# A decoder block on one core: queries of the cross-attention made feature-major, squares summed on PE, context products in pairs

### What is the reference?

```python
q = (hidden_states @ Wq).reshape(B, Sq, H, D)          # 16 heads of 128
k = (encoder_hidden_states @ Wk).reshape(B, Skv, H, D)
v = (encoder_hidden_states @ Wv).reshape(B, Skv, H, D)
q = rmsnorm(q, gq)                                      # over the 128 features of a head
k = rmsnorm(k, gk)
scores = jnp.einsum('bqhd,bkhd->bhqk', q, k) * scale
attn = jax.nn.softmax(scores, axis=-1)
out = jnp.einsum('bhqk,bkhd->bqhd', attn, v)
return out.reshape(B, Sq, H * D) @ Wo
```

### What was edited?

- The queries of a quarter are made feature-major at once: for each of its four heads, 128 columns of `xwq` are the stationary operand and the 128 tokens of `x1t` stream past (line 628 of the changed kernel). `qtok`, its transposes and `qjunk` are gone. ACT copies the quarter to `qt` (`q_copy`) and squares it to `qsq` (`q_square`), 512 columns each.
- `square_sums` sums the squares over the features on PE: a stationary operand of 32 columns with a single one in it sends head `t` of a quarter to column group `t` (32 output rows), and the column of the one says which quarter of the two it is. Two quarters make a half, copied by ACT to `qsum`. `sums_by_token` turns both halves into token-major with two small products against picked columns of the identity matrix; ACT copies the 16 columns to `qraw_ss`. POOL's `rq` now waits for that.
- PE's order in an iteration is new: the third quarter stands ahead of the weight transposes, the wo product ahead of the context products, these stand in two pairs, and the scores in two halves with the gate and up products and one of the square sums between them. The tables of the shared buffers follow.
- DVE adds the wo product right behind the down product's scaling, into a row of its own (`rw`), and finishes its norm before the gate and up pieces. The product with the silu moves behind the three score operations. On POOL the root for the wo row moves ahead of `rq`.

The code of the queries and of the sums, and of the order on PE:

```diff
-                    pe.wait_ge(sem("q_evac"), n - 1)
-                for k in range(KT):
-                    last = mm(bank(n % 2), x1t[:, (i % 2) * D + k * P:(i % 2) * D + (k + 1) * P],
-                              xwq[qn][:, k * BANK:(k + 1) * BANK], start=k == 0, stop=k == KT - 1)
+                    pe.wait_ge(sem("q_copied"), n - 1)
+                    pe.wait_ge(sem("q_squared"), n - 1)
+                for t in range(4):
+                    for k in range(KT):
+                        last = mm(bank(n % 2, P, t * P), xwq[qn][:, k * BANK + t * P:k * BANK + (t + 1) * P],
+                                  x1t[:, (i % 2) * D + k * P:(i % 2) * D + (k + 1) * P], start=k == 0, stop=k == KT - 1)
...
+            def square_sums(i, half):
+                bk = open_tp("qsum", i, half)
+                for j in range(2):
+                    n = 4 * i + 2 * half + j
+                    pe.wait_ge(sem("q_squared"), n + 1)
+                    for t in range(4):
+                        last = mm(ps[32 * t:32 * t + 32, bk * BANK:bk * BANK + P], onehot[:, 31 - j:63 - j],
+                                  qsq[:, j * BANK + t * P:j * BANK + (t + 1) * P], start=j == 0, stop=j == 1)
+                last.then_inc(sem("tp_done"), 1)
+
+            def sums_by_token(i):
+                pe.wait_ge(sem("tp_evac"), tp_of[("qsum", i, 1)] + 1)
+                bk = open_tp("qss", i)
+                pick = ident[:, :].rearrange("p (t r) -> p r t", t=4)[:, 0:2, :]
+                for half in range(2):
+                    last = mm(bank(bk, XH // 2, half * XH // 2), qsum[:, half * P:(half + 1) * P], pick, start=True, stop=True)
+                last.then_inc(sem("tp_done"), 1)
...
-            turns += [("cp", i - 1, n, "act") for n in range(2)] * prev
             turns += [("wo", i + 2, 0, "dve")] * nxt2
-            turns += [("cp", i - 1, n, "act") for n in range(2, 4)] * prev
+            turns += [("cp", i - 1, n, "act") for n in range(4)] * prev
...
-            tps += [("qt", i, 0), ("qt", i, 1), ("qt", i, 2)] * cur
+            tps += [("qsum", i, 0)] * cur
             tps += [("xqt", i - 2, 0)] * last2
-            tps += [("qt", i, 3)] * cur
+            tps += [("qsum", i, 1), ("qss", i, 0)] * cur
```

On ACT:

```diff
-                for t in range(4):
-                    h = qn * 4 + t
-                    A(qjunk[:, t * P:(t + 1) * P], bank(n % 2, P, t * P), ACT.Square, accum_out=qraw_ss[:, h:h + 1])
-                A(qtok[:, (n % 2) * BANK:(n % 2 + 1) * BANK], bank(n % 2), ACT.Copy).then_inc(sem("q_evac"), 1)
+                A(qt[:, qn * BANK:(qn + 1) * BANK], bank(n % 2), ACT.Copy).then_inc(sem("q_copied"), 1)
...
+                A(qsq[:, (n % 2) * BANK:(n % 2 + 1) * BANK], bank(n % 2), ACT.Square).then_inc(sem("q_squared"), 1)
```

More of the change, by code:

```diff
@@ L190, in decoder_block @@
         x1t = place("x1t", 2 * KT * P)
-        qtok = place("qtok", 2 * BANK)
-        qjunk = place("qjunk", BANK)
+        qsq = place("qsq", 2 * BANK)
+        qsum = place("qsum", 2 * P)
+        rw = place("rw", D)
         assert cursor[0] <= at_of["xwk"]
@@ L634, in open_tp @@
                 return 2 + n % 2
-            def q_transpose(i, n):
-                pe.wait_ge(sem("q_evac"), 4 * i + n + 1)
-                bk = open_tp("qt", i, n)
-                for t in range(4):
-                    last = nc.tensor.transpose(bank(bk, P, t * P), qtok[:, (n % 2) * BANK + t * P:(n % 2) * BANK + (t + 1) * P], ident[:, :])
+            def square_sums(i, half):
[13 more added lines that the diff above has]
+                    last = mm(bank(bk, XH // 2, half * XH // 2), qsum[:, half * P:(half + 1) * P], pick, start=True, stop=True)
                 last.then_inc(sem("tp_done"), 1)
@@ L650, in p_transpose, with scores @@
                     last.then_inc(sem("tp_done"), 1)
-            def scores(i):
-                pe.wait_ge(sem("tp_evac"), tp_of[("qt", i, 3)] + 1)
+            def scores(i, heads):
+                pe.wait_ge(sem("q_copied"), 4 * i + 1 + heads[-1] // 4)
                 if i >= 1:
                     pe.wait_ge(sem("s_read"), i)
-                for h in range(XH):
+                for h in heads:
                     for b2 in range(2):
@@ L660, in scores @@
                                   kt[:, (i * XH + h) * P + b2 * T:(i * XH + h) * P + (b2 + 1) * T], start=True, stop=True)
-                last.then_inc(sem("sc_done"), 1)
+                if h == XH - 1:
+                    last.then_inc(sem("sc_done"), 1)
             def context_sum(i, n):
@@ L740, in _ @@
                     q_quarter(i, 0)
+                    q_quarter(i, 1)
                 if last3:
@@ L749, in _ @@
                 if cur:
-                    q_quarter(i, 2)
-                    q_transpose(i, 0)
+                    square_sums(i, 0)
+                if nxt2:
+                    ttt_out(i + 2)
                 if prev:
@@ L766, in _ @@
                 if prev:
+                    context_sum(i - 1, 2)
                     context_sum(i - 1, 3)
+                if cur:
+                    scores(i, range(0, 8))
                 if last2:
@@ L774, in _ @@
                 if cur:
-                    scores(i)
+                    scores(i, range(8, XH))
+                    sums_by_token(i)
                 if prev:
@@ L961, in freed, with q_copy, q_square, q_quarter @@
                 ins.then_inc(sem("turn_act"), 1)
-            def q_quarter(i, qn):
+            def q_copy(i, qn):
                 n = 4 * i + qn
                 act.wait_ge(sem("q_done"), n + 1)
-                if n >= 1:
-                    act.wait_ge(sem("q_evac"), n)
-                if n >= 2:
-                    j, m = (i, qn - 2) if qn >= 2 else (i - 1, qn + 2)
-                    act.wait_ge(sem("tp_done"), tp_of[("qt", j, m)] + 1)
-                if qn == 0 and i >= 1:
-                    act.wait_ge(sem("rq_ready"), i)
-                for t in range(4):
-                    h = qn * 4 + t
-                    A(qjunk[:, t * P:(t + 1) * P], bank(n % 2, P, t * P), ACT.Square, accum_out=qraw_ss[:, h:h + 1])
-                A(qtok[:, (n % 2) * BANK:(n % 2 + 1) * BANK], bank(n % 2), ACT.Copy).then_inc(sem("q_evac"), 1)
+                if qn == 0 and i >= 1:
+                    act.wait_ge(sem("sc_done"), i)
+                A(qt[:, qn * BANK:(qn + 1) * BANK], bank(n % 2), ACT.Copy).then_inc(sem("q_copied"), 1)
+            def q_square(i, qn):
+                n = 4 * i + qn
+                if n >= 2:
+                    j, half = divmod(n // 2 - 1, 2)
+                    act.wait_ge(sem("tp_done"), tp_of[("qsum", j, half)] + 1)
+                A(qsq[:, (n % 2) * BANK:(n % 2 + 1) * BANK], bank(n % 2), ACT.Square).then_inc(sem("q_squared"), 1)
+            def q_quarter(i, qn):
+                q_copy(i, qn)
+                q_square(i, qn)
             def tp_out(kind, i, n=0):
@@ L981, in tp_out @@
                 act.wait_ge(sem("tp_done"), at + 1)
-                if kind == "qt":
-                    if n == 0 and i >= 1:
-                        act.wait_ge(sem("sc_done"), i)
-                    ins = A(qt[:, n * BANK:(n + 1) * BANK], src, ACT.Copy)
+                if kind == "qsum":
+                    ins = A(qsum[:, n * P:(n + 1) * P], src[:, 0:P], ACT.Copy)
+                elif kind == "qss":
+                    if i >= 1:
+                        act.wait_ge(sem("rq_ready"), i)
+                    ins = A(qraw_ss[:, :], src[:, 0:XH], ACT.Copy)
                 elif kind == "pt":
```

58 lines of the change are left out of this document (24 added, 34 removed).

### What did one profiled run look like?

How to read it: one execution, slowest core, us unless ns; L and a number is a source line. 1 busy time by engine, 2 the same in 40 slices (tenths; PEclk the granted TensorE clock), 3 DMA queues, 4 the chain that set the end, 5 groups by cost and what they waited for, 6 DMA issues and landing times.

```text
span 441.4 us, 10666 instructions
## 1 busy us (share of the span) xinstructions
PE 363.8 (82%) x4506; PEld 212.7 (48%) x4506; DVE 265.7 (60%) x494; ACT 218.0 (49%) x584; POOL 120.9 (27%) x132
## 2 busy tenths in 40 slices
PE   3999979779967835495899999999999999996942
PEld 2444845444434202343465565745657557473621
DVE  1488936389997885515143384673946728366564
ACT  3034955453624324073646757468475584743320
POOL 3033792013040041103033332343223433233001
PEclk9999969988968959599699999999999999996975
DMA  8990000000133000901010010100101000000000
GB/s 263 228 357 26 1 3 5 4 3 4 37 117 102 2 0 12 218 23 48 1 33 16 1 48 12 46 4 13 49 12 36 13 14 0 12 3 0 12 0 25
DMA packets 17630, 19.93 MB, mean 45 GB/s; under 512 B 3360, under 2 KB 15024, under 8 KB 17328
## 3 DMA queue, kind: packets, MB, share of 16 engines
q1 hardware_dynamic: 17552, 19.24, 16.2%
q10 hardware_dynamic: 32, 0.02, 0.0%
HBM read 18.07 MB, written 1.18 MB: 44 GB/s over the span
## 4 chain that ended last, share of the span: by engine, by line
PE 47%; DVE 23%; ACT 12%; POOL 8%; issue 7%; DMA 1%; SPq 1%; POOLq 0%; DVEq 0%; ACTq 0%
PE ps L626 9%; PE ps L535 6%; PE ps L446 5%; PE ps L672 5%; PE ps L680 3%; PE ps L525 3%; PE ps L640 3%; POOL pr L1525 3%; POOL pr L1527 3%; PE ps L649 2%; PE ps L572 2%; DVE pr L1382 2%; DVE pr L1379 2%; DVE sm L1393 2%; DVE mx L1381 2%
## 5 line engine op out<-in xcount | busy, mean ns | idle before, releaser
L626 PE MATMUL ps<-xwq,x1t 128*128 128x512 f32 x128 | 64.3, 630 | 1.0 <-ACT x1t L997 0.9
L680 PE MATMUL ps<-mvo,cxp 128*128 128x256 f32 x256 | 58.4, 382 | 0.1
L680 PEld LDWEIGHTS ps<-mvo,cxp 128*128 128x128 f32 x256 | 47.5, 190 | 6.8 <-issue 0.4
L535 PE MATMUL ps<-ctxt,xwk 128*128 128x512 f32 x64 | 39.0, 716 | 2.7 <-issue 2.4
L896 ACT ACTIVATE ksq<-ps 128x512 f32<-128x512 f32 x32 | 19.0, 593 | 37.7 <-PE ps L525 28.0
L975 ACT ACTIVATE qjunk<-ps 128x128 f32<-128x128 f32 x128 | 33.5, 280 | 8.3 <-PE ps L626 7.9
L626 PEld LDWEIGHTS ps<-xwq,x1t 128*128 128x128 f32 x128 | 23.5, 198 | 27.0 <-issue 24.2
L985 ACT ACTIVATE qt<-ps 128x512 f32<-128x512 f32 x32 | 19.2, 601 | 24.4 <-PE ps L640 24.3
L525 PE MATMUL ps<-ksq,onehot 128*32 128x512 f32 x64 | 22.1, 683 | 9.1 <-ACT ksq L896 9.1
L672 PE MATMUL ps<-pt,ctx 64*128 64x512 f32 x64 | 28.1, 659 | 0.2 <-ACT cxp L1006 0.2
L975 ACT ACTIVATION_READ_ACCUMULATOR qjunk<-ps 128x1 f32 x128 | 27.1, 212 | 0.0
(11 more groups left out here) (212 smaller groups left out, 734.9 us busy)
## 6 DMA issues: line engine op xcount, KB each, us to landing
rkb<-kscale SPq DMA_DIRECT2D x16, 256.0 KB, 4.0
xn<-in_x_dram SPq DMA_DIRECT2D x4, 512.0 KB, 5.5
ctx<-in_ctx_dram SPq DMA_DIRECT2D x4, 512.0 KB, 9.7
xwo<-in_L_xattn_Wo_dram SPq DMA_DIRECT2D x1, 2048.0 KB, 14.6
xwq<-in_L_xattn_Wq_dram SPq DMA_DIRECT2D x4, 512.0 KB, 5.7
w1n<-in_L_ffn_w_gate_up_dram SPq DMA_DIRECT2D x1, 1408.0 KB, 8.9
xwv<-in_L_xattn_Wv_dram SPq DMA_DIRECT2D x1, 1024.0 KB, 12.0
xwk<-in_L_xattn_Wk_dram SPq DMA_DIRECT2D x1, 1024.0 KB, 16.8
```

The source lines that it names most:

```text
L535: mm(bank(6 + n % 2), xwk[:, h * XD:(h + 1) * XD], ctxt[:, half * BANK:(half + 1) * BANK], start=True, stop=True)\
L626: last = mm(bank(n % 2), x1t[:, (i % 2) * D + k * P:(i % 2) * D + (k + 1) * P], xwq[qn][:, k * BANK:(k + 1) * BANK], start=k == 0, stop=k ...
L680: last = mm(bank(6 + turn_of[("y", i, 0)] % 2, D), cxp[:, h * P:(h + 1) * P], mvo[:, h * D:(h + 1) * D], start=h == 0, stop=h == XH - 1)
```

### How fast was the old version?

| what | value |
|---|---|
| runs without profile | 447.81 and 443.26 us, median 445.54 |
| the profiled execution | 443.31 us |
| its span in the trace | 441.4 us |
| mean granted clock of PE | 0.911 |
| busy share of the span | PE 82%, PEld 48%, DVE 60%, ACT 49%, POOL 27% |
| chain that ended last, by engine | PE 47%, DVE 23%, ACT 12%, POOL 8%, issue 7% |

### Did it help?

Run time went down by 4.0%.

The changed kernel takes 429.26 us (median of 11 runs, 424.40 to 433.82) against 445.38 (10 runs, 442.24 to 451.48) of the kernel before; the ratio is 0.960, 95% interval 0.955 to 0.966: faster. The medians are of all executions, the ratio of those that ran undisturbed, so one is not the quotient of the other. The forecast was 431. The profiled execution took 425.02 us, span 423.2, against 443.31 and 441.4.

What follows compares the result with a forecast made beforehand. PE's own work and the ring were taken as almost equally long. Terms gave -0.94 us, to 26.93 a full tile; all tiles and the tail summed to -12.4 from 443.31, forecast 431 us, range 420 to 446.

Steps and rivals of the forecast that it cites:

- the ring: Loop of gate products, evacuation, silu, DVE's product, score multiplication, POOL, exp, PE's transposes; claimed almost as long as PE's work.
- wait for `pr`: PE's wait for POOL ahead of the weight transposes; claimed to vanish, -1.08 us a full tile.
- first context pair: Its second product must wait for DVE's wo addition to free the buffer; claimed to cost +0.65 us a full tile.
- The 0.31: Cost in us of a shape excursion beyond its stream, read at the key sums; used for square sums and cut scores.
- Rival 5: On PE, changing shape costs nothing and the wo addition is half hidden: 1.6 us a tile more gained, 423; chance 0.08.
- Second tile: Third query quarter fills PE's 5.53 us idle gap before the transposes: -3.1 us, bounds -1.5 to -5.
- Tail: After the last score multiplication: later root unhidden, +0.95, paired context products give back -0.6; together +0.35 us.
- Loads as the bound (1): In the queries, each 128x128 load occupies its path for its whole 189 ns: +39 us, 470; chance 0.08.
- Load and pass pair (2): In the queries, each load-and-pass pair pays a little, 133 ns a pass: +10 us, 441; chance 0.11.
- Groups in turn (3): In the square sums, the four column groups run one after another: +20 us, 451; chance 0.06.
- New waits (4): On PE, turns of the two shared buffers hold it as long as `pr` did: +6.1 us, 437; chance 0.11.
- the chain to `p`: From scores to PE's transposes: ready after 11.6 us, PE arrives after 13.7 with third quarter ahead, 2 us to spare.

Runs made afterwards that it cites:

- run 512: Not a follow-up run: "run" is a verb here; in the keys' stage two column groups process 512 columns. No kernel or time belongs to it.
- the same again: The changed kernel with the wo product ahead of the down product, repeated in six further runs: 424.04 us, ratio 0.945 to the kernel before.
- wo ahead of down: The changed kernel with the wo product moved ahead of the down product on PE, in buffer order and on DVE: 424.00 us, ratio 0.946 to the kernel before.
- more sums in one group: The changed kernel with the sixteen square-sum passes of each half issued once more, all to one column group: 455.43 us, full tile 29.50.

### Why was the prediction right, and where its steps missed?

The mechanism held: PE's work and the ring were about equally long, the change shortened the ring by more than PE's work, and PE is the bound now. The number came nearer than its working: the forecast took 12.4 us off the execution of 443.31, and the profiled one took 18.3 less. That the median, 429.26 of executions from 424.40 to 433.82, lies 2 us from 431 is in part luck. By the prediction's own steps, for a full tile:

| step | predicted | measured |
|---|---|---|
| transposes of `qtok` | -1.9 | -1.89 |
| wait for `pr` | -1.08 | -1.08 |
| waits at the gate products | -0.30 | -0.49 |
| one context slot | -1.06 | -1.06 |
| query passes (113 ns, measured 111.6) | +0.35 | +0.27 |
| square sums (0.74 each, measured 0.58 and 0.57) | +1.5 | +1.15 |
| sums by token | +0.6 | +0.46 |
| the scores cut in two | +0.3 | +0.15 |
| first context pair | +0.65 | +0.65 |
| sum | -0.94 | -1.84 (the tile: -1.81) |

- **The mis-sized term is the cost of an excursion**, of leaving the 128x128 shape for a group of narrower products and coming back. The 0.31 was read from the keys' stage, where two groups run 512 columns. Here an excursion of square sums costs 0.15 (0.58 less a stream of 0.43), and the cut of the scores 0.15. The Trainium skill (TensorEngine Tiling (Array Packing), Key Properties) says that a change of the tiling mode drains the engine while tiles of one mode work beside one another; the runs are in line with both, with 0.15 us for the change of shape and 36 ns a pass over four groups against 108 in one. With the sums by token that is 0.64 of the 0.90 a tile. The gates' 0.19 is the second part: slots of 0.70 and 0.72 replace 0.75, 0.31 and 0.85. Rival 5 supposed that changing the shape costs nothing; half of that came, and its other half, a hidden wo addition, did not.
- **Second tile**, -3.1 forecast, -4.9 measured, inside its bounds. Two things came together. PE waits 2.46 us ahead of the third quarter and 0.30 behind the transposes where it had waited 5.53. And before, the clock fell during that wait to the lower level, 1.2 GHz, and stayed there from 209.5 to 216.5, with 4.66 us of work in it. Windows of before (first fence) and of after, from there on (columns as above, the clock is the third number from the right):

```profile
209.50:213.00 3.50, 1.16 (x6) 1.16 (x7) 2.22 (x3) 2.64 (x15) 0.00 (x0) 0.50 0.00 0
213.00:216.50 3.50, 3.50 (x8) 1.84 (x7) 0.00 (x0) 1.19 (x2) 0.00 (x0) 0.52 0.02 5
```

```profile
209.00:213.00 4.00, 3.70 (x43) 3.21 (x42) 1.30 (x2) 2.50 (x5) 0.00 (x0) 1.00 0.00 0
```

  Now the third quarter starts after 2.46 us without work, and the clock stays at the upper level of 2.4 GHz. The forecast took a price between the two clocks.

```profile
208.66 2.02 PE L628 MATMUL ps<-x1t,xwq 128*128 128x128 f32 x16 [2.46 <-ACT qsq L988]
```

  That it stays there is luck of this execution. In *the same again* (*wo ahead of down*, second profile) the clock was at the lower level from 209.5 to 212.9, around the end of the same wait:

```profile
209.82 3.51 PE L628 MATMUL ps<-x1t,xwq 128*128 128x128 f32 x16 [2.46 <-ACT qsq L988]
```

  The quarter's slot is 3.34 there against 1.86 in the first profile of that kernel, and the second tile 20.26 against 18.76. So an estimated 1.5 of the 4.9 us rest on the clock of this execution.

- **First tile**, -2.2 forecast, by a score multiplication at 200.7; it came at 201.17, though the queries began 1.16 later. **Third tile** -2.04 against -1.4, **last two** -2.65 each against -1.65: the same missing 0.9, less or more. (Twice the prediction's -1.7 is -3.4; it added -3.3, and the 0.1 changes nothing.)
- **Tail**, +0.35 forecast, +1.2 measured. The wait for `pr` starts the transposes 11.02 us behind the score multiplication, against 10.44 before: +0.6, as the later root has it. The rest lies behind it: the gate products and the next attention passes now fall into a stretch at the lower clock (a mean of 0.52 from 389.10 to 396.00), where before that stretch lay earlier. Over the kernels run, the tail took 48.4 to 53.2 us, so this difference is no larger than what the runs scatter; it is not settled further.
- **Rivals.** Loads as the bound (1): half true, with 111 ns in place of 189. Load and pass pair (2): refuted by 111.6. The row that it was read from does not carry it: six bf16 transposes in a slot of 0.55 are 92 ns each and not 80, and five of them start between 317.51 and 317.75, at most 60 ns apart on average; the rest of the slot lies around the sixth. So that row does not agree with the estimated 132 ns either. A nearer row was overlooked: the transposes of `qtok` are f32 passes of 128 columns, each with a 128-wide load (128 of both in the trace, a load of 141 ns), and four of them fill a slot of 0.43, 108 ns each. It spoke against rivals 1 and 2 before the run. Groups in turn (3): refuted by the slot of 0.58, and priced at +2.3 us a tile. New waits (4): refuted for the changed kernel, yet it is what happens when only the order is changed (1.45).
- **Not foreseen:** that the parts of the change need each other. The prediction added terms as if each held alone. It costed the third quarter by the chain to `p` only, and did not see ACT's copy of `hq` behind it.

### What carries over to other kernels?

Add up a change's parts with the waits that they share: two parts that each remove the same wait count it once, and one may cover the wait that the other opens, so take them apart on the chip before crediting either. Give a moved group of products the work that stands between it and the next user of its buffers; here half a score product was worth 0.86 us a tile and one query quarter 1.05. Where the start of a program scatters by more than the effect, compare a repeated stretch inside the executions, not their totals.

### What did the runs show of the hardware that was not expected?

- An f32 pass with its own 128x128 load takes 111 ns whether it streams 64 or 128 columns, though the profile gives such a load 192 ns: reported durations of loads overlap.
- Sixteen f32 passes of 128 columns into 32-column tiles take 1.73 us in one column group and 0.58 over four.
- PE's clock fell to half in a wait of 5.53 us in the second tile; 4.66 us of work then ran at half the clock, worth an estimated 2.3 us by the two levels. Around a wait of 2.46 at the same place it stayed up in the changed kernel and in *wo ahead of down*, and fell in *the same again* and in *more sums in one group*: the wait alone does not tell.
- The part ahead of the queries, the same in all kernels, took 185.7 to 198.2 us.
